# Linear attention through one key-value sum and a constant matrix of angles, and ternary expert weights made inside the first routing phase

## What was changed

Two things are changed. First, the phase that makes the experts' weights ternary is gone; the same work is done by a class `TernaryBeside` within the first routing phase. Its 16 parts (an up and a down matrix for each of eight experts) go through a ring of three buffers, and VectorE's work on them is put between the steps of the routing chain, which has become a generator. ScalarE adds the rounding constant in its scaling pass, in place; VectorE then subtracts it, takes the minimum with 1 into the bfloat16 result, and takes the maximum with -1 there. Some tiles of the routing phase share memory. The second router (`ffn_route`) uses the same code with nothing beside.

Second, the linear attention uses that q and k each sum to 1 over the 16 entries of a head: (1-q)·(1-k) = 14 + q·k. So the branch of complements is the first branch plus a matrix `near` (256 x 256, 14 times the product of the angles) applied to v. The complements, their key-value sums and their application are gone; a stage `far` multiplies `near` by v into a bank of its own, and `divide` handles a whole batch.

```diff
+class TernaryBeside:
+    RING = 3
...
+    def sync(self, sp):
+        for i in range(self.n):
+            t, (source, width, _, _, _) = self.of(i)
+            wait(sp, self.s_done, i - self.RING + 1)
+            sp.dma_start(self.raw[:, i % self.RING, 0:width], source(t)).then_inc(self.s_raw[i % self.RING], 16)
+
+    def scalar(self, act):
...
+        def sizes(i):
...
+            act.wait_ge(self.s_raw[i % self.RING], 16 * (i // self.RING + 1))
+            wait(act, self.s_all, i - 1)
+            wait(act, self.s_sums, i)
+            nc.scalar.activation(self.junk[:, 0:width], self.raw[:, i % self.RING, 0:width], ACT.Abs,
+                                 accum_out=self.sums[:, i % 2:i % 2 + 1]).then_inc(self.s_sums, 1)
+        def scale(i):
...
+            act.wait_ge(self.s_inv, i + 1)
+            raw = self.raw[:, i % self.RING, 0:width]
+            nc.scalar.activation(raw, raw, ACT.Identity, scale=self.inv[:, i % 2:i % 2 + 1],
+                                 bias=self.k.magic[:, 0:1]).then_inc(self.s_unit, 1)
+        for i in range(self.n + 1):
+            if i < self.n:
+                sizes(i)
+            if i > 0:
+                scale(i - 1)
...
+    def means(self, dve, i):
...
+        dve.wait_ge(self.s_all, i + 1)
+        v.tensor_scalar(avg, self.ps[i % 2][:, 0:1], 1.0 / count, 1e-5, ALU.mult, ALU.max).then_inc(self.s_mean, 1)
+        dve.wait_ge(self.s_mean, i + 1)
+        wait(dve, self.s_unit, i - 1)
+        v.reciprocal(inv, avg).then_inc(self.s_inv, 1)
+        v.tensor_copy(mean(t), avg)
+
+    def rounded(self, dve, i):
...
+        dve.wait_ge(self.s_unit, i + 1)
+        v.tensor_scalar(goal(t), self.raw[:, i % self.RING, 0:width], MAGIC, 1.0, ALU.subtract, ALU.min).then_inc(self.s_low, 1)
+        dve.wait_ge(self.s_low, i + 1)
+        v.tensor_scalar(goal(t), goal(t), -1.0, None, ALU.max).then_inc(self.s_done, 1)
...
 def route(...):
+    CHOOSING, PLACING = 30, 25
...
+        by_stage = range(0, min(6, n_extra)), range(min(6, n_extra), min(11, n_extra)), range(min(11, n_extra), n_extra)
...
-                pipeline(dve, PAIRS // CHUNK, [(0, hot)])
+                choosing, placing = choose(), place()
+                for i in by_stage[0]:
+                    for _ in range(CHOOSING // 6):
+                        next(choosing, None)
+                    extra.means(dve, i)
+                    if i > 0:
+                        extra.rounded(dve, i - 1)
+                for _ in choosing:
+                    pass
+                for i in by_stage[1]:
+                    extra.means(dve, i)
+                    extra.rounded(dve, i - 1)
+                    for _ in range(PLACING // 5):
+                        next(placing, None)
+                for _ in placing:
+                    pass
+                for t in range(PAIRS // CHUNK):
+                    for i in by_stage[2][t:t + 1]:
+                        extra.means(dve, i)
+                        extra.rounded(dve, i - 1)
+                    hot(t)
+                for i in range(n_extra)[-1:]:
+                    extra.rounded(dve, i)
...
 def linear_attention(...):
...
+                sp.dma_start(near[:, :, :], row_chunks(tables["near"])).then_inc(s_ones, 16)
+                sp.dma_start(near_sum[:, :], tables["near_sum"]).then_inc(s_ones, 16)
...
-                    for branch in range(2):
-                        for trig in range(2):
-                            last = nc.gpsimd.tensor_tensor(qs[:, branch, trig, :, :], q_t[:, branch, :, :],
-                                                           trig_rows[:, trig, :].unsqueeze(1).to_broadcast([P, C, S]), ALU.mult)
+                    for trig in range(2):
+                        last = nc.gpsimd.tensor_tensor(qs[:, trig, :, :], q_t[:, :, :],
+                                                       trig_rows[:, trig, :].unsqueeze(1).to_broadcast([P, C, S]), ALU.mult)
...
                 def sums(t, p):
...
                     for m in range(C):
-                        for branch in range(2):
-                            j = m * 2 + branch
-                            if j >= 2:
-                                pe.wait_ge(s_kv, KV * t + j - 1)
-                            for h in range(H):
-                                keys = qk[:, p, h, 1, m * P:(m + 1) * P] if branch == 0 else ck[:, p, h, m * P:(m + 1) * P]
-                                last = nc.tensor.matmul(
-                                    ps_n[1][:, branch, 0:2 * WIDE], keys, vs[:, p, h, :, m * HALF:(m + 1) * HALF, :],
-                                    start=(h == 0), stop=(h == H - 1))
-                            last.then_inc(s_kv_ps, 1)
+                        for h in range(H):
+                            last = nc.tensor.matmul(ps_n[:, m, 0:2 * WIDE], qk[:, p, h, 1, m * P:(m + 1) * P],
+                                                    vs[:, p, h, :, m * HALF:(m + 1) * HALF, :],
+                                                    start=(h == 0), stop=(h == H - 1))
+                        last.then_inc(s_kv_ps, 1)
+
+                def far(t, p):
+                    pe.wait_ge(s_v, t + 1)
+                    wait(pe, s_far, t)
+                    for h in range(H):
+                        for c in range(H):
+                            last = nc.tensor.matmul(ps_r[:, h * D:(h + 1) * D], near[:, c, h * P:(h + 1) * P],
+                                                    v_sb[:, p, c, :], start=(c == 0), stop=(c == H - 1))
+                    last.then_inc(s_r, 1)
...
-                pipeline(pe, B, [(M, turn_q), (F, project), (O, turn_o), (M, sums), (O, project_o), (0, turn_x), (M, apply)])
+                pipeline(pe, B, [(M, turn_q), (F, project), (O, turn_o), (M, sums), (O, project_o), (M, far), (0, turn_x), (M, apply)])
...
+                def divide(t, p):
+                    div.start(t)
+                    dve.wait_ge(s_n, t + 1)
+                    n = ps_n[:, :, 0:2 * WIDE].rearrange("p h (n d) -> p h n d", d=DV)
+                    nc.vector.tensor_scalar(den[:, 0, :, :], n[:, :, :, DH], 1e-6, None, ALU.max)
+                    for h in range(H):
+                        last = nc.vector.tensor_scalar(den[:, 1, h, :], n[:, h, :, DH], near_sum[:, h:h + 1], 1e-6, ALU.add, ALU.max)
+                    div.link(last)
+                    div.link(nc.vector.reciprocal(den[:, :, :, :], den[:, :, :, :]))
+                    div.link(nc.vector.tensor_tensor(both[:, :, :], den[:, 0, :, :], den[:, 1, :, :], ALU.add))
+                    div.end()
+
+                    wait(dve, s_o, t)
+                    nc.vector.tensor_tensor(prod[:, 0, :, :, :], n[:, :, :, 0:DH],
+                                            both[:, :, :].unsqueeze(3).to_broadcast([P, H, HEADS, DH]),
+                                            ALU.mult).then_inc(s_prod, 1)
+                    dve.wait_ge(s_r, t + 1)
+                    nc.vector.tensor_tensor(prod[:, 1, :, :, :], ps_r[:, :].rearrange("p (h n d) -> p h n d", h=H, n=HEADS),
+                                            den[:, 1, :, :].unsqueeze(3).to_broadcast([P, H, HEADS, DH]),
+                                            ALU.mult).then_inc(s_far, 1)
```

## What the kernel has to compute

```python
def weight_quant(w):                       # per expert: gp_w (256 -> 1024) and dp_w (512 -> 256)
    scale = 1.0 / jnp.maximum(jnp.mean(jnp.abs(w)), 1e-05)
    return jnp.clip(jnp.round(w * scale), -1, 1) / scale
...
probs = jax.nn.softmax(gate_logits, axis=-1)     # first router: 8 experts, the best 2, bounded capacity
topw, topi = jax.lax.top_k(probs, K)
...
# linear attention, per head (16 heads of 16): q and k are softmaxes over the 16 entries of the head
q = jax.nn.softmax(to_heads(q), axis=-1); k = jax.nn.softmax(to_heads(k), axis=-1); v = to_heads(v)
comp_q = 1.0 - q; comp_k = 1.0 - k
def feat(x):
    return jnp.concatenate([x * sin, x * cos], axis=-1)
def branch(qf_, kf_):
    kv = jnp.einsum('bhld,bhlm->bhdm', kf_, v)
    z = 1.0 / jnp.maximum(jnp.einsum('bhld,bhd->bhl', qf_, kf_.sum(axis=2)), EPS)
    return jnp.einsum('bhld,bhdm,bhl->bhlm', qf_, kv, z)
attn = branch(feat(q), feat(k)) + branch(feat(comp_q), feat(comp_k))
```

## Where the time went without the edit

| what | value |
|---|---|
| median of 3 runs | 3780.09 us (3779.14 to 3781.4) |
| the profiled execution: its own time, its span | 3779.76 us, 3777.8 us |
| busy: PE, DVE, ACT, POOL | 2924.8, 2763.9, 1777.6, 1541.8 us |
| share of the span: PE, DVE, ACT, POOL | 77%, 73%, 47%, 41% |
| mean granted TensorE clock | 0.926 |

### One profiled run, no edit

How to read it: one execution, slowest core, us unless ns; L and a number is a source line. 1 busy time by engine, 2 the same in 40 slices (tenths; PEclk the granted TensorE clock), 3 DMA queues, 4 the chain that set the end, 5 groups by cost and what they waited for, 6 DMA issues and landing times. The chain is left out here.

```text
span 3777.8 us, 68431 instructions
## 1 busy us (share of the span) xinstructions
PE 2924.8 (77%) x19242; PEld 2305.7 (61%) x19257; DVE 2763.9 (73%) x6297; ACT 1777.6 (47%) x3739; POOL 1541.8 (41%) x1786
## 2 busy tenths in 40 slices
PE   0022554999999824999799789999799999948887
PEld 0021222677776813888799778888666666636665
DVE  2737775888887194444488778888599999959997
ACT  4641664666665203444333222222155555548887
POOL 0512664565553202333366557666422222212232
PEclk9999666999999556999899989999899999979999
DMA  3301112112220203333212200000100001000000
GB/s 134 92 6 45 45 47 62 38 37 33 32 37 14 93 1 105 98 98 100 78 56 59 66 9 17 17 17 17 41 23 22 22 23 26 12 23 21 22 22 26
DMA packets 141130, 164.02 MB, mean 43 GB/s; under 512 B 41456, under 2 KB 124016, under 8 KB 140784
## 3 DMA queue, kind: packets, MB, share of 16 engines
q1 hardware_dynamic: 119920, 105.23, 9.0%
q0 software_dynamic: 21120, 57.70, 6.3%
HBM read 113.60 MB, written 49.28 MB: 43 GB/s over the span
## 5 line engine op out<-in xcount | busy, mean ns | idle before, releaser
L1475 ACT ACTIVATE xattn_probs<-xattn_shifted 128x308 f32<-128x308 f32 x512 | 235.6, 460 | 332.7 <-DVE xattn_shifted L1538 331.9
L1381 PE MATMUL xattn_ps_s<-xattn_k_diag,xattn_q_t 128*128 128x308 f32 x1024 | 350.0, 424 | 1.0 <-POOL xattn_k_diag L1300 1.0
L1388 PE MATMUL xattn_ps_p<-identity,xattn_probs 128*77 128x128 f32 x2048 | 311.9, 275 | 21.0 <-ACT xattn_probs L1475 20.7
L1481 ACT COPY xattn_p_t<-xattn_ps_p 77x512 f32<-77x512 f32 x512 | 290.4, 567 | 20.0 <-PE xattn_ps_p L1388 19.6
L1388 PEld LDWEIGHTS xattn_ps_p<-identity,xattn_probs 128*77 128x77 f32 x2048 | 243.6, 148 | 60.0 <-ACT xattn_probs L1475 42.7
L1300 POOL TENSOR_TENSOR xattn_k_diag<-xattn_k_t,same_head 128x616 f32<-128x616 f32 x128 | 160.7, 1279 | 153.0 <-ACT xattn_k_t L1459 152.3
L1847 PE MATMUL chosen_ps_h<-chosen_w,chosen_x_t 128*128 x816 | 209.8, 405 | 2.9 <-DVE chosen_x_t L1929 1.8
L2041 PE MATMUL shared_ps<-shared_x_t,shared_w 128*128 128x256 f32 x1536 | 197.2, 285 | 1.4 <-DVE shared_x_t L2111 1.4
L2041 PEld LDWEIGHTS shared_ps<-shared_x_t,shared_w 128*128 128x128 f32 x1536 | 191.2, 194 | 1.8 <-DVE shared_x_t L2111 1.8
L2264 POOL TENSOR_TENSOR linear_q_trig<-linear_q_t,linear_trig_rows 128x512 f32<-128x512 f32 x128 | 189.1, 1512 | 3.5 <-ACT linear_q_t L2402 3.5
L1847 PEld LDWEIGHTS chosen_ps_h<-chosen_w,chosen_x_t 128*128 128x128 f32 x816 | 148.8, 189 | 46.6 <-issue 12.5
(11 more groups left out here) (423 smaller groups left out, 8492.2 us busy)
## 6 DMA issues: line engine op xcount, KB each, us to landing
chosen_rows<-chosen_o SPq DMA_DIRECT2D x68, 256.0 KB, 2.2
ternary_experts_raw<-in_L_attn_gp_w SPq DMA_DIRECT2D x8, 1024.0 KB, 4.9
x_resident<-in_x SPq DMA_DIRECT2D x32, 256.0 KB, 2.7
x_rows<-gates_x_in SPq DMA_DIRECT2D x32, 256.0 KB, 2.1
attention_rows<-linear_out SPq DMA_DIRECT2D x32, 256.0 KB, 2.1
xattn_rows<-attention_rows SPq DMA_DIRECT2D x32, 256.0 KB, 2.7
out<-conv_x_out SPq DMA_DIRECT2D x32, 256.0 KB, 2.1
expert_rows<-experts_o SPq DMA_DIRECT2D x24, 256.0 KB, 2.1
```

The costliest lines, as they stand in the source:

```text
L1381: nc.tensor.matmul(ps_s[g % 2][:, 0:GROUP * SC], q_t[:, p, c, h * P:(h + 1) * P], k_diag[:, p, c, first:first + GROUP, :], start=True, sto ...
L1388: last = nc.tensor.transpose(ps_p[g % 2][0:SC, j * P:(j + 1) * P], probs[:, g % 2, j, :], k.identity[:, :])
L1475: nc.scalar.activation(probs[:, g % 2, :, :], shifted[:, g % 2, :, :], ACT.Exp).then_inc(s_p, 1)
L1481: nc.scalar.copy(p_t[0:SC, gg % 2, :, h * P:(h + 1) * P], ps_p[g % 2][0:SC, :].rearrange("p (n q) -> p n q", n=GROUP)).then_inc(s_pt, 1)
```

## A guess before measuring

Phases don't overlap, so each was judged alone: VectorE bounds routing; TensorE bounds linear attention before, VectorE's loop after. 3780 - 61 (weights) - 71 (linear attention) = 3648 us, 8 times in 10 between 3626 and 3674 us.

## On the chip

Run time went down by 4.0%.

| | before | after |
|---|---|---|
| median (lowest to highest), same chip | 3780.74 us (3779.14 to 3782.19) | 3630.23 us (3628.55 to 3634.11) |
| ratio | | 0.9603, 95% interval 0.9587 to 0.962 |
| span of the profiled execution | 3777.8 us | 3626.8 us |
| mean granted TensorE clock | 0.926 | 0.92 |

The kernel became 150.5 us faster; 3648 us was predicted, with a range from 3626 to 3674 us. The phases don't overlap, so the difference of the two spans of the profiled executions, 151.0 us, can be divided by the starts of instructions in the two timelines. The borders are the first constant load of the routing phase, its last conversion (of `source`), the first load of the linear attention and its last `linear_out`.

What follows compares the result with a forecast made beforehand.

Steps and rivals of the forecast that it cites:

- TensorE sets the period of the linear attention before the change: Linear attention: one period takes 16.03 us, with TensorE busy for 14.89 and VectorE for 12.82, so TensorE sets it.
- The handshake: Linear attention: TensorE loses about 1.1 us per batch waiting on the key-value sums; this goes with the change.
- After the change TensorE needs about 12.9 us per batch: Linear attention: application falls from 3.8 to 1.9 us, sums by 1.9, `far` adds about 1.8, leaving TensorE about 12.9 us.
- VectorE's loop closes at 13.8 us: Linear attention: VectorE's fixed order, from projection (3.0) to next projection, closes a loop of an estimated 13.8 us per batch.
- The weights phase of 99.5 us goes and routing grows by 38 us: Weights: the 99.5 us phase goes, its work moves into routing, which grows by 38 us: minus 61 us.
- VectorE's added work: Routing phase: VectorE sets the end, so the weights work counts in full, at the old price of 33 us.
- The small operations on the means: Routing phase: these small VectorE operations for the weights double in number; included in the 33 us.
- The waits: Routing phase: the ring of three hides most loads; 5 us added for its start and late 1 MB loads.
- The way to slower: VectorE stalls on every part, routing grows by over 110 us, period stays 16.03 us: about 3790 us; slower 0.02.

## Looking back

### Why the prediction held, and where its terms were off

The main cause of the gain is the shorter period of the linear attention: a batch takes 12.98 us instead of 16.03, which gives 93 of the 150 us; the weights give the other 57. With the new linear attention alone the kernel took 3687.1 us against 3782.4 us before. TensorE set the old period. Two things went from it: a wait for VectorE between the key-value sums (1.43 us) and, net of the new product, 1.8 us of TensorE's own work (14.60 us with the wait alone removed, 12.76 us in a period of the new kernel in which TensorE is busy throughout). Of the 1.8 us, 1.6 us came through, as a loop over TensorE and VectorE now takes longer than TensorE's work does. As to the weights, a phase of 99.5 us in which VectorE worked for 33 went away, and the same work beside the routing chain made the routing phase 43.1 us longer.

The forecast of 3648 us named both parts and their order of size; it was 18 us too high, and the result lies near the low end of its range. That it came within 18 us is in part luck: the linear attention gave 22 us more than was forecast and the weights 3 us less, and within the weights VectorE's work was put 5 us too high and its waits 11 us too low. Point by point:

**TensorE sets the period of the linear attention before the change.** Right. A period took 16.03 us with TensorE busy for 14.89. With the key-value sums spread over four banks in the kernel before, so that only TensorE's wait for VectorE's masking of the sums went, the kernel became 46.9 us faster, and a period took 14.60 us with TensorE busy in all of it.

**The handshake (that wait for the masking) costs about 1.1 us per batch.** Too small: the wait reads 1.14 us in a period, but its removal gave 1.43 us. The group of products behind it then started 1.31 us earlier against the one before it and took 0.10 us less. Its first weight load then ran 0.22 us ahead of it and no longer 0.01 us; that this is the reason for the 0.10 us is likely but was not shown. Taken away first, this handshake is half of what the linear attention gained (46.9 of 93 us), without any arithmetic saved.

**After the change TensorE needs about 12.9 us per batch.** Right to 0.1 us. With VectorE's stage for the rest of x put ahead of the output stage, which takes 0.6 us out of the loop, the complete kernel took 3623.6 us and its periods 12.8 us in the mean, with TensorE busy for 199.2 of 200 us. The product of `near` and v costs 1.89 us, as the output projection does; about 1.8 us was forecast.

**VectorE's loop closes at 13.8 us.** The loop goes from TensorE's projection of q and k over VectorE's softmax chain, masking, v, output and rest of x to the next projection. Its length is the step that failed: the loop exists and does set the period, but it takes 12.98 us. When the product of `near` and v was all but removed, which made TensorE's busy time 1.09 us shorter per period, the time stayed (3630.3 against 3630.2 us); when VectorE's stage order was then changed so that the loop was one stage shorter, the time fell by 18.8 us, and VectorE no longer waited for a projection. Its length can be read from the timeline of the kernel after:

```profile
2305.36 3.00 PE L2519 MATMUL linear_ps_qk<-linear_wqk,linear_x_t 128*128 128x512 f32 x12
...
2308.40 1.23 DVE L2640 TENSOR_TENSOR linear_z<-linear_ps_qk,linear_bqk 128x1024 f32<-128x1024 f32 x1 [0.62 <-PE linear_ps_qk L2519]
2309.66 1.22 DVE L2646 TENSOR_REDUCE linear_red<-linear_z 128x64 f32<-128x1024 f32 x1
2310.91 1.83 DVE L2648 TENSOR_TENSOR linear_z<-linear_z,linear_red 128x1024 f32<-128x1024 f32 x1
2311.61 1.61 POOL L2445 COPY linear_x_in<-x_resident 128x512 f32 x1
...
2312.67 0.77 DVE L2658 TENSOR_TENSOR linear_kv<-linear_ps_n,same_head 128x272 f32<-128x272 f32 x2
2313.36 0.67 DVE L2667 TENSOR_TENSOR linear_v<-linear_ps_a,linear_bv 128x512 f32<-128x512 f32 x1
2313.96 1.20 DVE L2672 TENSOR_REDUCE linear_red<-linear_exp 128x64 f32<-128x1024 f32 x1
...
2315.20 0.55 DVE L2674 RECIPROCAL linear_red<-linear_red 128x64 f32<-128x64 f32 x1
...
2315.78 1.25 DVE L2679 TENSOR_TENSOR linear_qk<-linear_exp,linear_red 128x1024 f32<-128x1024 f32 x1
...
2316.96 0.68 DVE L2628 TENSOR_TENSOR linear_out<-linear_ps_b,linear_bo 128x512 f32<-128x512 f32 x1
...
2317.56 0.68 DVE L2634 TENSOR_TENSOR linear_x_t<-linear_ps_a,linear_x_t 128x512 fp32r<-128x512 f32 x1
...
2318.34 2.99 PE L2519 MATMUL linear_ps_qk<-linear_wqk,linear_x_t 128*128 128x512 f32 x12
```

From the start of the projection to VectorE's taking of its result are 3.04 us, from there to the end of the rest of x 9.84 us, then 0.10 us to the next projection: 12.98 us. VectorE's ten rows sum to 10.08 us but take 9.84 us: where an instruction doesn't need the one before it, it starts 0.07 to 0.08 us before that one's recorded end, and where it does, 0.03 to 0.04 us behind it. The forecast gave 13.8 us as an estimate without the sizes of its parts, so which of them was too long stays open. The trace of the kernel before already held the figure:

```profile
2287.57 3.02 PE L2329 MATMUL linear_ps_qk<-linear_wqk,linear_x_t 128*128 128x512 f32 x12
...
2290.71 1.22 DVE L2455 TENSOR_TENSOR linear_z<-linear_ps_qk,linear_bqk 128x1024 f32<-128x1024 f32 x1 [1.29 <-PE linear_ps_qk L2329]
...
2294.95 0.78 DVE L2475 TENSOR_TENSOR linear_kv<-linear_ps_n,same_head 128x272 f32<-128x272 f32 x2
...
2297.57 0.44 DVE L2475 TENSOR_TENSOR linear_kv<-linear_ps_n,same_head 128x272 f32<-128x272 f32 x1 [0.47 <-PE linear_ps_n L2361]
...
2302.14 0.67 DVE L2449 TENSOR_TENSOR linear_x_t<-linear_ps_a,linear_x_t 128x512 fp32r<-128x512 f32 x1
```

The projection to its taking is 3.14 us. From there to the end of the rest of x are 12.10 us, of which 2.28 us, from 2295.73 to 2298.01, are the two maskings that go and the waits before them. That leaves 12.96 us.

With 13.8 us the forecast gave 2.2 us per batch for 32 batches, 71 us. By the first and the last taking of q and k, which lie 31 periods apart, the mean period went from 16.00 to 12.99 us: 3.0 us each, 93 us in all.

**The weights phase of 99.5 us goes and routing grows by 38 us.** The first is right: routing starts 100.7 us earlier, of which 0.9 us come from a shorter gate phase. Routing grew by 43.1 us.

VectorE's added work was put at 33 us and was 28.0 us (68.27 to 96.25 us): the clipping pass was 1.76 us on 3072 float32 elements and is now 0.69 us on 2048 bfloat16 elements plus 0.43 us on 1024. The small operations on the means were said to double in number; they went from five to six per expert. By the Trainium skill, VectorE: DVE Perf Modes, section "The perf-mode tier table (the rule you actually need)", a `tensor_scalar` of 2048 elements takes 693 ns in bfloat16 and 1227 ns in float32. The trace agrees: the clipping pass, bfloat16 to bfloat16, has a median of 694 ns, and the pass that reads the float32 tile 1.22 us.

The waits were put at 5 us, for the start and for late loads, and this is the second term that was mis-sized: they were 13.2 us for sums over rows, 0.9 us for a scaling pass and 2 us at the start. Four waits of 1.91 us, 7.6 us in all, had a cause that was not thought of: TensorE, in fixed order, did the addition over rows behind the sixteen products of the routing table. With only that order exchanged the waits for sums fell to 6.1 us and the kernel took 3623.8 us instead of 3630.2. The trace of the kernel after shows what stood ahead of the other four waits:

```profile
169.16 0.63 ACT L731 ACTIVATE route_score<-logits 128x512 f32<-128x512 f32 x1 [10.78 <-DVE logits L780]
169.69 1.90 ACT L125 ACTIVATE route_sizes_junk<-route_raw 128x2048 bf16<-128x2048 f32 x1
...
172.44 0.16 DVE L152 TENSOR_SCALAR route_weight_avg<-route_ps_w 128x1 f32<-128x1 f32 x1 [1.94 <-PE route_ps_w L144]
...
198.25 1.91 ACT L125 ACTIVATE route_sizes_junk<-route_raw 128x2048 bf16<-128x2048 f32 x1 [1.91 <-DMA route_raw<-in_L_attn_gp_w]
...
200.93 0.16 DVE L152 TENSOR_SCALAR route_weight_avg<-route_ps_w 128x1 f32<-128x1 f32 x1 [2.55 <-PE route_ps_w L144]
```

The first, 1.94 us, lies behind ScalarE's sum of the first part's sizes, which in ScalarE's fixed order follows the exponential of the softmax; whether the load of that part had landed before it could have run is not shown. Before the other three (2.55, 0.32 and 0.73 us, 3.6 us in all) ScalarE had itself waited for the load of that part, as the forecast had guessed. Whether a larger ring would shorten these was not tried.

**The way to slower.** The forecast had named one: every part would stall VectorE for a whole round of load, sum, scale and rounding, so that routing grows by over 110 us, and the product of `near` and v and the longer division would keep the period at 16.03 us. Neither happened. Over the 16 parts VectorE waited 14.1 us for them, the period fell to 12.98 us, and TensorE stood in no wait before the product of `near` and v.

### What to carry to other kernels

Work beside a serial chain costs the engine of that chain its busy time plus the waits that other engines' fixed orders put in front of it: look where in TensorE's or ScalarE's program the small step stands that the chain waits for, and put it ahead of the long one. In a software pipeline, compare two numbers before and after a change: the busiest engine's work per period, and the longest closed loop through several engines, taken from start to start in the timeline, not as a sum of durations. Here they ended at about 12.8 and 12.98 us, so neither less work for TensorE nor a shorter loop alone brings much more: the one gave nothing, the other 0.2 us per period. With both together, in the kernel that leaves out the product of `near` and v, the mean period was 12.46 us, and there VectorE was busy for 98% of the time.

### What was not expected of the hardware

In these traces single instructions of VectorE and GpSimd take longer where they lie beside each other. GpSimd's copy of x took 0.61 us per batch before the change (18.2 us for 30 copies) and has a median of 1.61 us after it; VectorE's subtraction L2648 takes 1.23 us at its shortest and has a median of 1.83 us, about as before the change (1.85 us), so only the copy is new in this. GpSimd's scaling of the queries was still running when the subtraction began at 2310.91, and the copy, begun at 2311.61, ended 0.48 us after the subtraction:

```profile
2309.16 2.50 POOL L2453 TENSOR_TENSOR linear_q_trig<-linear_q_t,linear_trig_rows 128x512 f32<-128x512 f32 x2
...
2310.91 1.83 DVE L2648 TENSOR_TENSOR linear_z<-linear_z,linear_red 128x1024 f32<-128x1024 f32 x1
2311.61 1.61 POOL L2445 COPY linear_x_in<-x_resident 128x512 f32 x1
```

With the product of `near` and v all but removed and two of VectorE's stages exchanged, the copy had a median of 0.62 us again, and the subtraction went from 1.23 to 2.36 us and back from batch to batch, and VectorE's periods from 12.05 to 12.92 us with it. The subtraction lies in the loop that sets the period of the kernel after, so the 0.6 us that it takes above its shortest are a part of the 12.98 us. The Trainium skill, SBUF — State Buffer, section "SBUF: two separate sides", says that the two engines share a pair of ports under an exclusive lock, held for a whole instruction, which a VectorE operation with two inputs in SBUF needs against a GpSimd operation that reads it. These start and end times agree with that; no run here isolated it.
